# A second score buffer, a third P buffer, a softmax spread over three slots, and attention outputs sent through DRAM

## The chip, the cores and the metric

The kernel runs on the 8 cores of one Trainium2 chip. Every core runs the same program on its own part of the tokens, and the cores do not talk to each other. The metric is the device time of the slowest core, in microseconds (us). Three executions of the kernel before took 4620.53, 4625.01 and 4800.52 us; the median is 4625.01 us.

## What is computed

One transformer layer on x of shape 2 x 4096 x 2048: causal attention with low-rank queries and keys, a residual sum and a layer norm, then a feed-forward part (a shared MLP of 8192 inner columns plus a routed one of 1024), another residual sum and another layer norm. The part that the change touches is attention:

```python
q_nope = (q_c @ wq_up.T).reshape(bs, seq_len, NH, D_NOPE)      # NH = 16, D_NOPE = 128
q_pe   = (q_c @ wq_rope.T).reshape(bs, seq_len, NH, D_ROPE)    # D_ROPE = 64
kv_up  = (kv_c @ wkv_up.T).reshape(bs, seq_len, NH, D_NOPE + D_V)
scores = jnp.einsum('bqhd,bkhd->bhqk', q, k) * scale
scores = jnp.where(causal[None, None], scores, -jnp.inf)
probs  = jax.nn.softmax(scores.astype(jnp.float32), axis=-1)
out    = jnp.einsum('bhqk,bkhd->bqhd', probs, v)
return out.reshape(bs, seq_len, NH * D_V) @ wo.T
```

## The kernel before

A core has 1024 query tokens of one sequence, in 8 blocks of 128, spread so that block t (1 to 8) attends to the first t*512 keys. The program has five stages, with a barrier between them: A makes the queries and spills them to DRAM; B makes the compressed keys `kvc_bf` for all 4096 tokens; C is attention; D multiplies with `wo`, adds the residual and norms; E is the feed-forward part. The change lies in C, and in what D and E read.

**Stage C** loops over 16 heads. The work of one head `h` in one block `t` is called a slot. `emit_s` computes a slot, from t = 8 down to 1:

- TensorE computes the scores into two PSUM tiles `pa` of 1024 columns, used in turn. Every fill is 4 matmuls of 512 columns for 1024 keys: two with 128 rows (L775) and two with 64 rows (L779).
- ScalarE copies each full `pa` to `S_sb`, the one f32 score buffer (L792). VectorE copies the last 512 columns with the causal mask added (L799), then takes the row maximum (L810) and scales it to `smn` (L813).
- ScalarE computes the exponential from `S_sb` into a bf16 buffer `P2[u2]` with row sums (L819). There are two P buffers, used in turn over all slots, so this waits until the transposes out of the P of two slots ago have landed (L818).
- VectorE takes the reciprocal of the sum (L826) and scales P in place (L829).

The copies of slot t wait for the exponential of slot t+1 (L791, L798), since both use `S_sb`.

`emit_softmax` queues the transposes on SyncE (SP): for each slot, t DMA transposes of 128 x 512 from P into `Pt` (L850), then a wait until they have all landed (L851). Over a head that is 8+7+...+1 = 36 transposes. The transposes of a slot wait for its scaling (L839) and, from the second head on, for the matmuls of the head before that read the same part of `Pt` (L842): quarter `qd` of them after `qd`+1 groups of 4 key chunks.

`emit_pv` multiplies V with `Pt`: 48 matmuls on TensorE (L870, L872, L876) into PSUM `pO`, called PV here. It waits for all transposes of its head and until both `pa` tiles have been emptied (L858 to L861). VectorE then copies `pO` to its head's columns of `O_bf` in SBUF (L882). `emit_kbuild` and `emit_vbuild` make K and V of two heads at a time on TensorE, with ScalarE (L724) and VectorE (L751) emptying `pa`.

Each engine runs its instructions in the order in which the program emits them. The loop over heads emits for head `h`: slots 8 and 7, PV of head `h-1`, slots 6 to 1, the transposes of head `h`, and, after every odd head but the last, the K and V of the next pair. PV of the last head stands alone at the end. So PV of heads 1, 3, ..., 13 comes after a K/V build; PV of heads 0, 2, ..., 14 does not. In the program the `t`th slot's maximum, exponential and scaling stand together, before anything of slot t-1.

**Stage D** starts with three issues: `xsum` from `xo` (8 MB, SP, L1007) and, on the GpSimd queue (POOL), slices of `wo` (cast to bf16, L1016). For each of 16 output chunks and two halves of the tokens it runs 16 matmuls on `O_bf` (L1029) and adds the PSUM into `xsum` (L1042). Stage E reuses `O_bf` as its buffer `h_buf`.

Of the kernel before, what the change touches and what calls it, by code (L numbers as in the profile page):

```python
# [8 lines left out]
F32 = mybir.dt.float32  # L9
# [35 lines left out]
def build_nc(debug=False):  # L45
# [27 lines left out]
    qspn = nc.dram_tensor("qspn", [NH, 128, TOK], BF16, kind="Internal").ap()  # L73
    qspp = nc.dram_tensor("qspp", [NH, DR, TOK], BF16, kind="Internal").ap()

    dbg = {}
# [7 lines left out]
    with st:  # L84
# [3 lines left out]
        def sb(name, shape, dt):  # L88
            return st.enter_context(nc.sbuf_tensor(name, shape, dt))
# [359 lines left out]

        O_bf = sb("O_bf", [128, NH * TOK], BF16)  # L450
        stBC = ExitStack()
# [192 lines left out]
        with ExitStack() as stC:  # L644
            def sbC(name, shape, dt):
                return stC.enter_context(nc.sbuf_tensor(name, shape, dt))
            K2 = sbC("K2", [128, 2 * S], BF16)
            V2 = [sbC(f"V2_{i}", [128, 2 * S], BF16) for i in range(2)]
            wkg = [sbC(f"wkgC{i}", [128, NKC * 512], BF16) for i in range(2)]
            S_sb = sbC("S_sb", [128, S], F32)  # L650
            P2 = [sbC("P2_0", [128, S], BF16),
                  sbC("P2_1", [128, 7 * 512], BF16)]
            Pt = sbC("Pt", [128, NPT], BF16)
# [12 lines left out]
            s_qp = [pswd(), pswd()]  # L666
            s_wkg = [pswd(), pswd()]
            s_tp = sem("s_tpC")
            s_qfree = psem()
# [84 lines left out]

            def emit_s(h, slots, exp_at, scl_at, u2_of):
                u = h % 2
                hh = h % 2
                if slots[0] == 8:
                    s_paC[0].wait(ten)
                    s_paC[1].wait(ten)  # L760
                    s_qn[u].wait(ten)
                    s_qp[u].wait(ten)
                    s_sexp.wait(sca)
                    s_smax.wait(vec)
                    s_sscl.wait(sca)
                for t in slots:
                    qc0 = (t - 1) * 128
                    nun = (t + 1) // 2
                    for uu in range(nun):
                        width = min(1024, t * 512 - uu * 1024)  # L770
# [17 lines left out]
                        if moff > 0:  # L788
                            cov.wait(sca)
                            if t < 8:  # L790
                                sca.wait_ge(s_sexp.h, exp_at[t + 1])  # L791
                            i2 = sca.activation(S_sb[:, base:base + moff],  # L792
                                                pa[w][:, 0:moff], AF.Copy)
                            s_paC[w].inc(i2)
                        if uu == nun - 1:
                            cov.wait(vec)
                            if t < 8:
                                vec.wait_ge(s_sexp.h, exp_at[t + 1])  # L798
                            i2 = vec.tensor_tensor(  # L799
                                S_sb[:, base + moff:base + width],  # L800
                                pa[w][:, moff:width], masksb[:], ALU.add)
                            s_paC[w].inc(i2)
                    c = t - 1
                    gs = _gslot[0]
                    _gslot[0] += 1
                    u2 = gs % 2
                    u2_of[t] = u2
                    s_paC[0].wait(vec)
                    s_paC[1].wait(vec)
                    s_smax.inc(vec.reduce_max(smx[:, c:c + 1],  # L810
                                              S_sb[:, 0:t * 512], axis=AX))
# [4 lines left out]
                    s_smax.wait(sca)  # L816
                    if gs >= 2:
                        sca.wait_ge(s_tp.h, tp_count_after(gs - 2))  # L818
                    i = sca.activation(P2[u2][:, 0:t * 512],  # L819
                                       S_sb[:, 0:t * 512], AF.Exp,  # L820
                                       bias=smn[:, c:c + 1], scale=SCALE,
                                       accum_out=ssum[:, c:c + 1])
                    s_sexp.inc(i)
                    exp_at[t] = s_sexp.n
                    vec.wait_ge(s_sexp.h, exp_at[t])
                    s_sscl.inc(vec.reciprocal(srcp[:, c:c + 1],  # L826
                                              ssum[:, c:c + 1]))
                    s_sscl.wait(vec)
                    s_sscl.inc(vec.tensor_scalar(  # L829
                        P2[u2][:, 0:t * 512], P2[u2][:, 0:t * 512],  # L830
                        srcp[:, c:c + 1], 0.0, ALU.mult, ALU.add))
                    scl_at[t] = s_sscl.n

            _gslot = [0]

# [19 lines left out]
            def emit_pv(h, tp_q):  # L855
# [6 lines left out]
                for kc in range(32):  # L862
# [29 lines left out]
            for h in range(NH):  # L892
                g = h // 2
                if h % 2 == 0 and g + 2 <= 7:
                    load_wkg(g + 2)
                exp_at, scl_at, u2_of = {}, {}, {}
                emit_s(h, [8, 7], exp_at, scl_at, u2_of)
                if h >= 1:
                    emit_pv(h - 1, tpq[h - 1])
                emit_s(h, [6, 5, 4, 3, 2, 1], exp_at, scl_at, u2_of)  # L900
                tpq[h] = emit_softmax(h, scl_at, u2_of)
                if h % 2 == 1 and g + 1 <= 7:
# [4 lines left out]
            emit_pv(NH - 1, tpq[NH - 1])  # L907
            if debug:
                s_oev.wait(gps)
                i = gps.dma_start(dbg["d_obf"], O_bf[:])  # L910
                s_spill.inc(i, 16)
                s_spill.wait(gps)
            barrier()
# [3 lines left out]

        xsum = sb("xsum", [128, NDC * TOK], F32)
        st1 = sb("st1", [1, 512], F32)
        st2 = sb("st2", [1, 512], F32)  # L920
# [74 lines left out]
        with ExitStack() as stD:  # L995
            def sbD(name, shape, dt):
# [12 lines left out]
            s_ldxs.inc(i, 16)  # L1009
            wo_r = wo_.rearrange("(c p) o -> p c o", p=128)  # L1010

# [10 lines left out]
            for oc in range(NDC):  # L1022
                sl = oc % 3
                for tt in range(2):
                    w = tt % 2
                    s_evD[w].wait(ten)
                    s_wo[sl].wait(ten)
                    for ic in range(NDC):
                        i = ten.matmul(  # L1029
                            pd[w][:], wo_sl[sl][:, ic * 128:(ic + 1) * 128],  # L1030
                            O_bf[:, ic * TOK + tt * 512: ic * TOK + tt * 512 + 512],
                            start=(ic == 0), stop=(ic == NDC - 1))
# [24 lines left out]
        with ExitStack() as stE:  # L1057
            def sbE(name, shape, dt):
                return stE.enter_context(nc.sbuf_tensor(name, shape, dt))
            comb_bc = O_bf[:, 10240:10240 + TOK]  # L1060
            h_buf = O_bf
            gs = [sbE(f"gsE{i}", [128, 512], BF16) for i in range(2)]
# [14 lines left out]
            cc = sbR("cc", [128, 8], F32)  # L1077
            crow = O_bf[0:1, 9216:9216 + TOK]
            stR = ExitStack()
# [293 lines left out]
```

## Time and profile before

| | |
|---|---|
| median of three executions | 4625.01 us |
| the profiled execution, with launch | 4625.01 us |
| span of its slowest core (core 3) | 4624.0 us |
| spans of the other cores | 4551.3 to 4618.3 us |
| TensorE busy | 3377.5 us (73% of the span) |
| VectorE busy | 1548.7 us (33%) |
| ScalarE busy | 886.7 us (19%) |
| stage C, from the first scores to the last copy of `pO` | about 1083 to 2541 us of the span |
| stage D, its first issue | 2541.3 us |

Busy shares are averages over five stages with different limits. In stage C the useful view is the chain of waits, which names at each moment what the next step waited for, and the timeline of single instructions around the points where a head ends and the next begins. Times in the rows are us from the start of the span of core 3; durations are us unless marked ns. "SPq" is SyncE's own sequencer; a row "DMA Pt<-P" of the chain is one transpose from issue to landing.

### The profile page before, as it was taken

What the parts mean: (1) busy time and instruction counts of PE and PEld (TensorE: products, weight loads), DVE (VectorE), ACT (ScalarE), POOL (GpSimd) and SP (SyncE); (2) the same over time, 40 slices, a digit from 0 to 9 for tenths busy, and PEclk for the clock granted to TensorE, in tenths of its full rate; (3) what the DMA queues carried; (4) which work ended last, traced back from release to release, by engine and by line L of the source; (5) the groups of instructions that cost most, each with busy time, mean ns of one, the idle gap of its engine ahead of it and who ended that gap; (6) DMA issues with size and microseconds to landing.
All of it is one profiled execution on the core that took longest, in us unless ns stands there. A gap on an engine that the chain in (4) does not pass through costs nothing.

```text
span 4624.0 us, 39703 instructions; the slowest of 8 cores (4551.3 to 4624.0 us)
## 1 busy us (share of the span) xinstructions
PE 3377.5 (73%) x13690; PEld 1346.3 (29%) x13690; DVE 1548.7 (33%) x2223; ACT 886.7 (19%) x1040; POOL 296.6 (6%) x335
## 2 busy tenths in 40 slices
PE   3678746646756667567565764999999999999993
PEld 1223312212212123122121320344444444444430
DVE  1114524443444444444443133122122122222244
ACT  1111101113343433433443010000000000000011
POOL 0010000000000000000000100101111111111100
PEclk9989978876766666567675887999999999999996
DMA  7052252303222322322322814656856757756701
GB/s 109 0 71 30 20 76 38 49 8 61 55 61 56 66 49 52 76 56 49 62 52 57 133 13 55 57 71 55 90 69 61 82 71 66 87 70 63 89 4 73
DMA packets 749412, 273.25 MB, mean 59 GB/s; under 512 B 700961, under 2 KB 730145, under 8 KB 749218
## 3 DMA queue, kind: packets, MB, share of 16 engines
q0 software_dynamic: 421312, 171.20, 33.1%
q1 hardware_dynamic: 327906, 99.51, 9.7%
q8 instruction: 116, 1.90, 0.2%
q14 instruction: 78, 0.64, 0.1%
HBM read 344.80 MB, written 14.68 MB: 78 GB/s over the span
## 4 chain that ended last, share of the span: by engine, by line
PE 58%; DMA 12%; SPq 10%; DVE 9%; issue 5%; ACT 4%; another core or an unknown queue 1%; DVEq 0%; ACTq 0%; POOL 0%; POOLq 0%
PE pdnE L1266 11%; SPq L850 10%; PE pgE L1223 10%; PE puE L1231 9%; DMA Pt<-P 5%; PE ppeA L403 4%; PE pdD L1029 2%; PE paC L742 2%; DMA wgE<-sg 2%; PE pkvB L527 2%; PE paC L715 2%; PE pqcA L311 2%; DVE smx L810 2%; PE paC L775 2%; PE paC L779 2%
## 5 line engine op out<-in xcount | busy, mean ns | idle before, releaser
L775 PE MATMUL paC<-K,qnC 128*128 128x512 bf16 x576 | 304.4, 528 | 442.7 <-ACT S_sb L792 340.3
L1223 PE MATMUL pgE<-x1b,wgE 128*128 128x512 bf16 x2304 | 533.5, 386 | 34.6 <-DMA wgE<-sg 32.5
L1231 PE MATMUL puE<-x1b,wuE 128*128 128x512 bf16 x2304 | 520.8, 379 | 1.0 <-DMA wuE<-su 1.0
L1266 PE MATMUL pdnE<-O_bf,wdE 128*128 128x512 bf16 x2304 | 503.6, 382 | 23.7 <-issue 23.7
L819 ACT ACTIVATE P<-S_sb,smn 128x4096 bf16<-128x4096 f32 (+7 forms) x128 | 283.6, 2215 | 554.6 <-DVE smn L813 308.9
L1242 DVE CAST usE<-puE 128x512 bf16<-128x512 f32 x144 | 99.5, 691 | 867.0 <-ACT gsE L1238 507.2
L1238 ACT ACTIVATE gsE<-pgE 128x512 bf16<-128x512 f32 x144 | 86.0, 597 | 1411.6 <-PE puE L1231 1207.2
L810 DVE TENSOR_REDUCE smx<-S_sb 128x1 f32<-128x4096 f32 (+7 forms) x128 | 326.7, 2553 | 15.5 <-DVE S_sb L799 5.3
L1223 PEld LDWEIGHTS pgE<-x1b,wgE 128*128 128x128 bf16 x2304 | 228.0, 99 | 318.2 <-issue 55.6
L1266 PEld LDWEIGHTS pdnE<-O_bf,wdE 128*128 128x128 bf16 x2304 | 225.9, 98 | 301.4 <-issue 34.5
L779 PE MATMUL paC<-kr_bf,qpC 64*128 64x512 bf16 x576 | 305.8, 531 | 0.0
L1231 PEld LDWEIGHTS puE<-x1b,wuE 128*128 128x128 bf16 x2304 | 225.3, 98 | 273.5 <-issue 2.4
L792 ACT ACTIVATE S_sb<-paC 128x1024 f32<-128x1024 f32 (+1 forms) x256 | 228.6, 916 | 277.2 <-PE paC L779 262.8
L1289 DVE TENSOR_TENSOR xsum<-xsum,pdnE 128x512 f32<-128x512 f32 x256 | 175.9, 687 | 286.0 <-PE pdnE L1266 286.0
L775 PEld LDWEIGHTS paC<-K,qnC 128*128 128x128 bf16 x576 | 58.6, 102 | 649.0 <-issue 649.0
L715 PE MATMUL paC<-kvc_bf,wkgC 128*128 128x512 bf16 x512 | 145.1, 451 | 88.5 <-DVE S_sb L799 49.8
L403 PE MATMUL ppeA<-qc_bf,wrA 128*32 128x512 bf16 x768 | 170.9, 379 | 44.0 <-ACT qpef L415 44.0
L527 PE MATMUL pkvB<-xkB,wkd_sb 128*128 128x512 bf16 x512 | 137.2, 429 | 47.4 <-DMA xkB<-xf 47.4
L799 DVE TENSOR_TENSOR S_sb<-paC,masksb 128x512 f32<-128x512 f32 x128 | 87.9, 687 | 216.0 <-PE paC L779 216.0
L826 DVE RECIPROCAL srcp<-ssum 128x1 f32<-128x1 f32 x128 | 20.9, 163 | 405.9 <-ACT P L819 405.9
L1029 PE MATMUL pdD<-O_bf,woD 128*128 128x512 bf16 x512 | 112.9, 384 | 37.4 <-DMA woD<-wo 37.4
L545 PE MATMUL pstB<-sqB,ones_c 128*1 128x512 f32 x64 | 38.5, 687 | 137.1 <-ACT sqB L540 137.1
(188 smaller groups left out, 2898.1 us busy)
## 6 DMA issues: line engine op xcount, KB each, us to landing
wgE<-sg POOLq DMA_DIRECT2D x64, 512.0 KB, 9.4
wuE<-su POOLq DMA_DIRECT2D x64, 512.0 KB, 10.2
wdE<-sd POOLq DMA_DIRECT2D x64, 512.0 KB, 18.4
xkB<-xf POOLq DMA_DIRECT2D x8, 2048.0 KB, 16.8
Pt<-P SPq DMA_TRANSPOSE x576, 2.4
xsum<-xo SPq DMA_DIRECT2D x1, 8192.0 KB, 35.4
woD<-wo POOLq DMA_DIRECT2D x16, 512.0 KB, 6.7
out<-xsum SPq DMA_DIRECT2D x1, 8192.0 KB, 22.0
```

The lines of the kernel that those rows point to most:

```text
L403: i = ten.matmul(ppe[:, g * 512:(g + 1) * 512], wr_sl[sl][:, rc * DR + g * 32: rc * DR + g * 32 + 32], qc_bf[:, rc * TOK + tt * 512: rc * ...
L527: i = ten.matmul(pkv[u][:], wkd_sb[:, dc * KVR + rc * 128: dc * KVR + rc * 128 + 128], xk[sl][:, dc * 512:(dc + 1) * 512], start=(dc == 0) ...
L715: i = ten.matmul(pa[w][:, bk * 512:bk * 512 + 512], wkg[sl][:, rc * 512 + hh * 128: rc * 512 + hh * 128 + 128], kvc_bf[:, rc * S + tq * 10 ...
L775: ten.matmul(pa[w][:, bk * 512:bk * 512 + 512], qn_sl[u][:, qc0:qc0 + 128], K2[:, hh * S + o: hh * S + o + 512], start=True, stop=False)
L779: i = ten.matmul(pa[w][:, bk * 512:bk * 512 + 512], qp_sl[u][:, qc0:qc0 + 128], kr_bf[:, o: o + 512], start=False, stop=True)
L792: i2 = sca.activation(S_sb[:, base:base + moff], pa[w][:, 0:moff], AF.Copy)
L810: s_smax.inc(vec.reduce_max(smx[:, c:c + 1], S_sb[:, 0:t * 512], axis=AX))
L819: i = sca.activation(P2[u2][:, 0:t * 512], S_sb[:, 0:t * 512], AF.Exp, bias=smn[:, c:c + 1], scale=SCALE, accum_out=ssum[:, c:c + 1])
L850: s_tp.inc(syn.dma_start(dst, src, transpose=True), 16)
L1223: i = ten.matmul(pg[w][:], wg_sl[sl][:, dc * 128:(dc + 1) * 128], x1b[:, dc * TOK + tt * 512: dc * TOK + tt * 512 + 512], start=(dc == 0), ...
L1231: i = ten.matmul(pu[w][:], wu_sl[sl][:, dc * 128:(dc + 1) * 128], x1b[:, dc * TOK + tt * 512: dc * TOK + tt * 512 + 512], start=(dc == 0), ...
L1266: i = ten.matmul(pdn[w][:], wd_sl[dsl][:, oc * 128:(oc + 1) * 128], h_buf[:, ic2 * TOK + tt * 512: ic2 * TOK + tt * 512 + 512], start=(ic2 ...
```

## The change

1. `S_sb` becomes two buffers `S2`, slot t using `S2[t % 2]`; the copies of slot t now wait for the exponential of slot t+2, and those of slots 8 and 7 for none.
2. There are three P buffers instead of two, and the exponential waits for the transposes of three slots ago.
3. Within `emit_s`, the exponential of slot t+1 is emitted after the maximum of slot t, and the reciprocal and scaling of slot t+2 after that. After slot 1, the exponential of slot 1 and the scalings of slots 2 and 1 follow.
4. `O_bf` no longer exists in stages B and C. The copy of `pO` goes to one of two staging tiles `ostg`, and GpSimd's queue stores it (256 KB) to DRAM, `osp`. In stage D the queue waits for these stores and loads all of it (4 MB) into `O_sb`, ahead of the first `wo` slice; the first matmul waits for it. Stages D and E use `O_sb` in the place of `O_bf`.

The loop over heads still calls `emit_s` for slots 8 and 7, then `emit_pv` of the head before, then `emit_s` for slots 6 to 1.

```diff
-            S_sb = sbC("S_sb", [128, S], F32)
-            P2 = [sbC("P2_0", [128, S], BF16),
-                  sbC("P2_1", [128, 7 * 512], BF16)]
+            S2 = [sbC("S2_0", [128, S], F32),
+                  sbC("S2_1", [128, 7 * 512], F32)]
+            P2 = [sbC(f"P2_{i}", [128, S], BF16) for i in range(3)]
+            ostg = [sbC(f"ostg{i}", [128, TOK], BF16) for i in range(2)]
...
+                def emit_exp(t):
+                    c = t - 1
+                    gs = 8 * h + (8 - t)
+                    u2 = gs % 3
+                    u2_of[t] = u2
+                    sca.wait_ge(s_smax.h, smax_at[t])
+                    if gs >= 3:
+                        sca.wait_ge(s_tp.h, tp_count_after(gs - 3))
+                    i = sca.activation(P2[u2][:, 0:t * 512],
+                                       S2[t % 2][:, 0:t * 512], AF.Exp,
+                                       bias=smn[:, c:c + 1], scale=SCALE,
+                                       accum_out=ssum[:, c:c + 1])
+                    s_sexp.inc(i)
+                    exp_at[t] = s_sexp.n
+
+                def emit_scale(t):
+                    c = t - 1
+                    vec.wait_ge(s_sexp.h, exp_at[t])
+                    s_sscl.inc(vec.reciprocal(srcp[:, c:c + 1],
+                                              ssum[:, c:c + 1]))
+                    s_sscl.wait(vec)
+                    s_sscl.inc(vec.tensor_scalar(
+                        P2[u2_of[t]][:, 0:t * 512], P2[u2_of[t]][:, 0:t * 512],
+                        srcp[:, c:c + 1], 0.0, ALU.mult, ALU.add))
+                    scl_at[t] = s_sscl.n
...
-                            if t < 8:
-                                sca.wait_ge(s_sexp.h, exp_at[t + 1])
-                            i2 = sca.activation(S_sb[:, base:base + moff],
+                            if t <= 6:
+                                sca.wait_ge(s_sexp.h, exp_at[t + 2])
+                            i2 = sca.activation(SP[:, base:base + moff],
                                                 pa[w][:, 0:moff], AF.Copy)
...
-                            if t < 8:
-                                vec.wait_ge(s_sexp.h, exp_at[t + 1])
+                            if t <= 6:
+                                vec.wait_ge(s_sexp.h, exp_at[t + 2])
...
+                    smax_at[t] = s_smax.n
+                    if t + 1 <= 8 and (t + 1) in smax_at:
+                        emit_exp(t + 1)
+                    if t + 2 <= 8 and (t + 2) in exp_at:
+                        emit_scale(t + 2)
+                if slots[-1] == 1:
+                    emit_exp(1)
+                    emit_scale(2)
+                    emit_scale(1)
...
                 vec.wait_ge(s_pvq.h, PVQ0 + 8 * (h + 1))
-                s_oev.inc(vec.tensor_copy(O_bf[:, h * TOK:(h + 1) * TOK],
-                                          pO[:]))
+                if h >= 2:
+                    vec.wait_ge(s_osp[h % 2].h, s_osp[h % 2].n)
+                s_oev.inc(vec.tensor_copy(ostg[h % 2][:], pO[:]))
+                s_oev.wait(gps)
+                s_osp[h % 2].inc(
+                    gps.dma_start(osp[:, h * TOK:(h + 1) * TOK],
+                                  ostg[h % 2][:]), 16)
...
+            s_ldo = pswd()
+            s_osp[0].wait(gps)
+            s_osp[1].wait(gps)
+            s_ldo.inc(gps.dma_start(O_sb[:], osp), 16)
...
+                    if oc == 0 and tt == 0:
+                        s_ldo.wait(ten)
```

## Rows read from the trace of the kernel before

**Rows 1.** The page, chain that ended last: shares by engine, then by line.

```profile
PE 58%; DMA 12%; SPq 10%; DVE 9%; issue 5%; ACT 4%; another core or an unknown queue 1%; DVEq 0%; ACTq 0%; POOL 0%; POOLq 0%
PE pdnE L1266 11%; SPq L850 10%; PE pgE L1223 10%; PE puE L1231 9%; DMA Pt<-P 5%; PE ppeA L403 4%; PE pdD L1029 2%; PE paC L742 2%; DMA wgE<-sg 2%; PE pkvB L527 2%; PE paC L715 2%; PE pqcA L311 2%; DVE smx L810 2%; PE paC L775 2%; PE paC L779 2%
```

**Rows 2.** Windows, PV start to PV start: us; PE, PEld, DVE, ACT, POOL busy; clock; DMA.

```profile
2206.79:2284.65 77.86, 44.16 (x120) 11.94 (x121) 35.89 (x42) 32.68 (x32) 1.11 (x2) 0.61 0.33 66
2284.65:2390.78 106.13, 73.21 (x312) 31.63 (x313) 45.69 (x50) 40.78 (x40) 1.09 (x2) 0.73 0.26 49
2467.23:2529.80 62.57, 29.00 (x91) 9.15 (x92) 28.24 (x35) 22.47 (x24) 0.00 (x0) 0.61 0.36 76
```

**Rows 3.** Chain in order of time (start us, us, what): transposes, then TensorE.

```profile
2254.46 2.45 DMA Pt<-P
...
2259.62 2.44 DMA Pt<-P
...
2265.58 0.54 PE paC L779
```

**Rows 4.** Timeline (start, us, engine, line, tiles, idle before), head end without a build.

```profile
2262.14 0.72 ACT L819 ACTIVATE P<-S_sb,smn 128x512 bf16<-128x512 f32 x1 [3.90 <-DMA Pt<-P]
...
2269.46 0.69 DVE L799 TENSOR_TENSOR S_sb<-paC,masksb 128x512 f32<-128x512 f32 x1 [5.79 <-PE paC L779]
...
2283.60 0.69 DVE L799 TENSOR_TENSOR S_sb<-paC,masksb 128x512 f32<-128x512 f32 x1 [3.06 <-PE paC L779]
...
2284.65 0.59 PE L870 MATMUL pOC<-Pt,V 128*128 128x512 bf16 x1 [1.22 <-DVE S_sb L799]
```

**Rows 5.** Timeline, slots 8 and 7 after a K/V build, to PV's first matmul.

```profile
2192.39 4.42 DVE L810 TENSOR_REDUCE smx<-S_sb 128x1 f32<-128x4096 f32 x1
2196.92 0.15 DVE L813 TENSOR_SCALAR smn<-smx 128x1 f32<-128x1 f32 x1
2197.22 3.71 ACT L819 ACTIVATE P<-S_sb,smn 128x4096 bf16<-128x4096 f32 x1 [5.04 <-DVE smn L813]
...
2201.39 1.28 DVE L829 TENSOR_SCALAR P<-P,srcp 128x4096 bf16<-128x4096 bf16 x1
...
2205.74 0.69 DVE L799 TENSOR_TENSOR S_sb<-paC,masksb 128x512 f32<-128x512 f32 x1 [3.06 <-PE paC L779]
...
2206.79 0.59 PE L870 MATMUL pOC<-Pt,V 128*128 128x512 bf16 x1 [1.23 <-DVE S_sb L799]
```

**Rows 6.** Timeline, the same PV: first transposes, copy of `pO`, slot 6.

```profile
2210.25 2.69 SPq L850 DMA_TRANSPOSE Pt<-P  x2
...
2216.36 1.22 DVE L882 CAST O_bf<-pOC 128x1024 bf16<-128x1024 f32 x1 [0.62 <-PE pOC L876]
...
2220.54 0.69 DVE L799 TENSOR_TENSOR S_sb<-paC,masksb 128x512 f32<-128x512 f32 x1 [2.96 <-PE paC L779]
...
2224.86 0.15 DVE L813 TENSOR_SCALAR smn<-smx 128x1 f32<-128x1 f32 x1
```

**Rows 7.** Windows of TensorE alone: us, busy (matmuls), granted clock, DMA share, GB/s.

```profile
2186.20:2194.10 7.90, 7.82 (x24) 1.00 0.00 0
2206.79:2209.90 3.11, 3.11 (x8) 0.51 0.00 0
2260.20:2273.60 13.40, 12.97 (x24) 0.50 0.19 39
```

**Rows 8.** Chain, the wait at the start of stage D.

```profile
2541.88 35.30 DMA woD<-wo
```

**Rows 9.** DMA issues: out<-in, queue, count, KB each, median us to landing.

```profile
xsum<-xo SPq DMA_DIRECT2D x1, 8192.0 KB, 35.4
...
woD<-wo POOLq DMA_DIRECT2D x8, 512.0 KB, 7.0
...
qnC<-qspn POOLq DMA_DIRECT2D x14, 256.0 KB, 3.5
```

**Rows 10.** Windows inside stage D's first wait: columns as in rows 2.

```profile
2551.00:2556.00 5.00, 0.00 (x0) 0.00 (x0) 0.00 (x0) 0.00 (x0) 0.00 (x0) 0.50 0.97 244
```

More of the change, by code:

```diff
@@ L667, in build_nc @@
             s_wkg = [pswd(), pswd()]
+            s_osp = [pswd(), pswd()]
             s_tp = sem("s_tpC")
@@ L753, in emit_vbuild, with emit_s @@
                     s_paC[w].inc(i)
-            def emit_s(h, slots, exp_at, scl_at, u2_of):
+            def emit_s(h, slots, stt):
                 u = h % 2
                 hh = h % 2
+                smax_at, exp_at, scl_at, u2_of = stt
+                def emit_exp(t):
[22 more added lines that the diff above has]
+                    scl_at[t] = s_sscl.n
                 if slots[0] == 8:
@@ L796, in emit_s @@
                             cov.wait(vec)
-                            if t < 8:
-                                vec.wait_ge(s_sexp.h, exp_at[t + 1])
+                            if t <= 6:
+                                vec.wait_ge(s_sexp.h, exp_at[t + 2])
                             i2 = vec.tensor_tensor(
-                                S_sb[:, base + moff:base + width],
+                                SP[:, base + moff:base + width],
                                 pa[w][:, moff:width], masksb[:], ALU.add)
@@ L815, in emit_s @@
                         ALU.mult, ALU.add))
[L816 to L834, printed above, removed]
+                    smax_at[t] = s_smax.n
[7 more added lines that the diff above has]
+                    emit_scale(1)
             def emit_softmax(h, scl_at, u2_of):
@@ L895, in build_nc @@
                     load_wkg(g + 2)
-                exp_at, scl_at, u2_of = {}, {}, {}
-                emit_s(h, [8, 7], exp_at, scl_at, u2_of)
+                stt = ({}, {}, {}, {})
+                emit_s(h, [8, 7], stt)
                 if h >= 1:
                     emit_pv(h - 1, tpq[h - 1])
-                emit_s(h, [6, 5, 4, 3, 2, 1], exp_at, scl_at, u2_of)
-                tpq[h] = emit_softmax(h, scl_at, u2_of)
+                emit_s(h, [6, 5, 4, 3, 2, 1], stt)
+                tpq[h] = emit_softmax(h, stt[2], stt[3])
                 if h % 2 == 1 and g + 1 <= 7:
@@ L907, in build_nc @@
             emit_pv(NH - 1, tpq[NH - 1])
[L908 to L912, printed above, removed]
             barrier()
@@ L918, in build_nc @@
         xsum = sb("xsum", [128, NDC * TOK], F32)
+        O_sb = sb("O_sb", [128, NH * TOK], BF16)
         st1 = sb("st1", [1, 512], F32)
@@ L1009, in build_nc @@
             s_ldxs.inc(i, 16)
+            s_ldo = pswd()
+            s_osp[0].wait(gps)
+            s_osp[1].wait(gps)
+            s_ldo.inc(gps.dma_start(O_sb[:], osp), 16)
+            if debug:
+                s_ldo.wait(gps)
+                i = gps.dma_start(dbg["d_obf"], O_sb[:])
+                s_spill.inc(i, 16)
             wo_r = wo_.rearrange("(c p) o -> p c o", p=128)
@@ L1030, in build_nc @@
                             pd[w][:], wo_sl[sl][:, ic * 128:(ic + 1) * 128],
-                            O_bf[:, ic * TOK + tt * 512: ic * TOK + tt * 512 + 512],
+                            O_sb[:, ic * TOK + tt * 512: ic * TOK + tt * 512 + 512],
                             start=(ic == 0), stop=(ic == NDC - 1))
@@ L1059, in sbE @@
                 return stE.enter_context(nc.sbuf_tensor(name, shape, dt))
-            comb_bc = O_bf[:, 10240:10240 + TOK]
-            h_buf = O_bf
+            comb_bc = O_sb[:, 10240:10240 + TOK]
+            h_buf = O_sb
             gs = [sbE(f"gsE{i}", [128, 512], BF16) for i in range(2)]
@@ L1077, in build_nc @@
             cc = sbR("cc", [128, 8], F32)
-            crow = O_bf[0:1, 9216:9216 + TOK]
+            crow = O_sb[0:1, 9216:9216 + TOK]
             stR = ExitStack()
```

9 lines of the change are left out of this document (3 added, 6 removed).

## Prediction

> **What bounds the kernel now.** I read the page's chain first, to see which stages the change can touch. TensorE has most of it, but in the feed-forward part, which does not change. SP's transposes, with their landings, have 15% (SPq L850 and DMA Pt<-P) [rows 1]: that is stage C, and the change is there. Then the windows, from the start of one PV to the start of the next. Such a cycle takes 77.86 us without a K/V build and 106.13 us with one. No engine is full: in 77.86 us TensorE is busy 44.16, VectorE 35.89, ScalarE 32.68 [rows 2]. So a cycle is set by an order of waits, and I followed it in the chain and the timeline. It has three parts, here for the cycle that starts at 2206.79 [rows 5]:
>
> 1. *Opening*, PV's start to the first transpose of the next head: 2206.79 to 2210.25, 3.46 us [rows 5, 6]. P of slot 8 was scaled by 2202.67 (2201.39 + 1.28), and PV needs only to be through its first group.
> 2. *Transposes*, one after the other, to the last landing of slot 4. I call that moment T4: 2254.46 + 2.45 = 2256.91. That is 46.66 us. T3, the same for slot 3, is 2259.62 + 2.44 = 2262.06, so T3 - T4 = 5.15 us [rows 3].
> 3. *Head end*, T4 to the next PV: 2284.65 - 2256.91 = 27.74 us [rows 4]. The exponential of slot 1 starts at 2262.14, at T3, since P has two buffers. The scores of the next head's slot 8 are complete, with mask, at 2270.15, and its maximum and exponential follow. Slot 7 can't be copied before that exponential is done, and PV stands behind slot 7 on TensorE: mask of slot 7 at 2283.60, PV at 2284.65. The transposes themselves had ended long before. Slots 2 and 1 need, after T3, one issue more (1.28 us, from the 5.15 - 2.45 of slot 3 over two issues, less hand-offs) and two landings of 2.45, about 6.5 us: 2268.5, which is T4 + 11.6.
>
> **The change part by part.** The sum is made against the profiled execution: span 4624.0 us, its time 4625.01 us, which is also the median. One us is launch.
>
> *Head end, no build: a gain.* With three P buffers slot 1's exponential starts at T4, 5.15 us earlier. With two score buffers slot 7 no longer waits for slot 8's exponential. Up to slot 8's mask nothing else changes: it ran from T3 + 7.40 to T3 + 8.09 [rows 4], so now T4 + 7.4 to 8.1. TensorE goes straight on: it finishes slot 8 at T4 + 7.3, at 0.54 us a matmul in this part [rows 3]. Slot 7 is 14 matmuls (3.5 fills of 4). Its first two fills (8 matmuls) end at T4 + 11.6; its third needs the copy of the first, done by then, and the rest ends at T4 + 7.3 + 14 x 0.54 = T4 + 14.9. VectorE is free: slot 8's maximum (4.42 us [rows 5]) ends at T4 + 12.7. Mask and hand-off cost 1.1 us (2283.60 to 2284.65 [rows 4]), so PV starts at **T4 + 16.0**. That is behind the last transpose at T4 + 11.6, which becomes the next bound. Gain 27.74 - 16.0 = 11.7 us, for the 8 PVs with no build before them: **-94 us**.
>
> *Head end with a build.* The build, behind slot 1's exponential, also starts 5.15 us earlier. After it the matmuls are fast and slot 7 waits for VectorE: maximum and `smn` of slot 8 end at 2196.92 + 0.15 = 2197.07; mask 0.1 later; PV 1.05 after that, at 2198.2, where it was 2206.79 [rows 5]: 8.6 us. Gain 13.8 us, for 7 PVs: **-96 us**.
>
> *Opening: a loss.* The scaling of slot t+2 is emitted after the maximum of slot t. Slot 8's scaling is therefore emitted after slot 6's maximum, and slot 6 stands behind PV of the head before, on TensorE (its matmuls) and on VectorE (the copy of `pO`, L882). So the first transpose of a head, which overlapped PV, now waits for all of PV, the matmuls, copies and mask of slot 6, its maximum, and then reciprocal and scaling of slot 8. All of this is in the trace: PV starts at 2206.79, `pO` is copied at 2216.36, slot 6 is masked at 2220.54, its `smn` ends at 2225.01 [rows 5, 6]. Reciprocal and scaling take 1.7 us with hand-offs (the exponential of slot 8 ends at 2201.0 with its accumulator, the scaling at 2202.67 [rows 5]). First transpose at 2226.75: PV + 19.96 us instead of PV + 3.46. Nothing in it got cheaper: slot 6 ended on TensorE's work, not on the wait that the change removes. Loss 16.5 us in each of the 15 heads with a PV before them: **+248 us**. Head 0 has no PV, but waits for slots 7 and 6 where it waited for one exponential: two masks (0.69) and two maxima (3.9 and 3.3, as 4.42 us by width), less the exponential's 3.71, at slow matmuls; by the same steps about **+9 us**, between 5 and 12.
>
> *Transposes: nothing.* From slot 7 on the scalings stay ahead: slot 7's is done about 5.4 us after slot 8's (mask 0.7, maximum 2.8 by width, `smn`, 1.5), while slot 8's 8 transposes need over 10. With three P buffers the later exponentials wait for a landing and then have two slots' transposes as cover. Without that cover each slot would add its 1.5 to 4 us. Bounds -1 to +1 us a head.
>
> *TensorE's clock.* The 14 matmuls before a PV run at the lower level, granted 0.50 (1.2 GHz), for 13.40 us of near-unbroken work (12.97 busy) [rows 7]; the first 8 matmuls of that PV too, granted 0.51 for 3.11 us. After a build slot 8's matmuls run at 1.00. There the idle 8 us before slot 7 are gone in the new order, and only some 2 us lie between slot 7 and PV. I take these 7 PVs at full clock from the start, half of 3.11 us less: **-11 us**; nothing less is the other bound. For the 8 others I take the slow rows as they are. The Trainium skill, page "TensorE: Matmul & The Clock Gate", section "Part 1: The HAM clock gate (the "warmup" mystery)", says that sustained matmul activity releases the throttle. The 13.40 us at 0.50 disagree; a reader who goes by the page gets the first rival below.
>
> *Outputs through DRAM.* 16 stores of 256 KB: the nearest row is the load of 256 KB, 3.5 us [rows 9]. They start as PV ends, while SP now waits for slot 6, and `ostg` is free two heads later: 0, bound 1 us a head if a transpose is met. The added wait of GpSimd's queue for the copy holds up only the next loads of queries, due after slot 1. In stage D the first `wo` slice took 35.30 us [rows 8] and `xsum` 35.4 [rows 9], with the DMA engines full (share 0.97, 244 GB/s [rows 10]). `xsum` and three slices, 8.39 + 3 x 0.52 = 9.9 MB in 35.3 us, are 280 GB/s; at that rate 4.19 MB more take 15 us. But a `wo` slice alone takes 7.0 us for its 0.52 MB [rows 9], so its pieces are the slow ones in that mean, and large pieces cost less; the last store's landing (3.5) is hidden by `xsum`. I take **+12 us**, bounds +4 (only `O_sb` at half the rate, then `wo`) and +20 (one after the other, store first).
>
> Sum: -94 - 96 + 248 + 9 - 11 + 12 = **+68 us**, less a us or so by which slot 8's transposes were paced by PV's groups before: **+66**. 4624 + 66 + 1 = **4691**.
>
> **Rivals.**
>
> - *A: the matmuls of slots 8 and 7 run fast in the no-build head ends too.* For: TensorE's work there now runs on into PV with no gap of 6 us. Against: the row of 13.40 us at 0.50. Then slot 7 waits for slot 8's maximum as after a build, PV starts at T4 + 12.1 instead of 16.0, and saves 1.6: 8 x 5.5 = 44 us. 4647.
> - *B: the third P buffer does not bring slot 1 forward*, because of another wait in front of its exponential on ScalarE. For: each exponential now has a copy and an exponential before it that wait for transposes. Against: by the order above slot 2's exponential is free a slot earlier. It costs 5.15 x 15 = 77 us: 4768.
> - *C, the other side: slot 8's scaling does not wait for slot 6*, or that wait finds cover. Then openings stay at 3.46 and the head-end gains stand: 4691 - 248 - 9 = 4434. The change is worth something from the point where the opening grows by less than (94 + 96 + 11) / 15 = 13.4 us, against 16.5. For: 3 us a head decide the sign. Against: the emission order is fixed, and each engine keeps it.
> - *D: the change does nothing*, since both waits were covered: PV at T4 + 27.7, no loss either. The rows of the head end speak against it.
>
> **How the numbers follow.** My case 0.64, A 0.14, B 0.13, C 0.05, D 0.02, other 0.02. Mine itself spreads 25 us either way: -11 or 0 for the clock, 8 for stage D, 15 for a us a head. So 4666 to 4716. The range takes in A and stops there: 4642 to 4718. 2% of 4625 is 92 us, about what a measurement of this kernel can tell from no change. Slower by over 2% (from 4717.5): B and the edge of mine, 0.19. Faster by over 2%: C, 0.05. Within: 0.76.
>
> **What would show it.** In the new profile SP's first transpose of a head should start 20 us after PV's first matmul, behind slot 8's scaling; PV should start 16 us after T4; "ACT waits for DVE smn" should shrink and SP's wait for the scaling grow. Cycles should be near 82 us without a build and 107 with one. The last cycle, with no head end to gain on, should grow from 62.57 us [rows 2] to 79. Stage D's first matmul should start 47 us after its first issue. The forecast is wrong if openings are much under 20 us (cheaper slot 6), if the clock in the head ends is 1.00, or if the scalings of later slots come late.

## The result, and the profile after

The changed kernel is slower: 1.0235 times the kernel before, 95% interval 1.0199 to 1.027, some 109 us of 4625. That it is slower is clear; whether by more than 2% the interval leaves open. The ratio makes 4734 us; the profiled execution took 4722.11 us. Some executions of every version are some per cent longer, at a lower granted clock on one die or both: the ratios leave them out, and where one was profiled the rows below are from a core of the die that it spared. The slowest core is now core 6, with a span of 4721.1 us; the same core took 4605.1 before. The forecast was 4691 us, range 4642 to 4718: the direction was right, the time lies above the range, and the forecast loss of 66 us was two fifths too small.

The page of the changed kernel, chain that ended last (by engine, by line), answers to [rows 1]. L867 is the transpose, which was L850; its share has grown by a point.

```profile
PE 59%; SPq 11%; DMA 11%; DVE 9%; issue 4%; ACT 3%; another core or an unknown queue 1%; DVEq 0%; ACTq 0%; POOL 0%; POOLq 0%
PE pdnE L1294 11%; SPq L867 11%; PE puE L1259 9%; PE pgE L1251 9%; DMA Pt<-P 5%; PE ppeA L404 4%; DMA wuE<-su 3%; PE paC L810 3%; PE paC L806 2%; PE pdD L1057 2%; PE paC L744 2%; PE paC L717 2%; PE pkvB L527 2%; PE pqcA L312 2%; PE pOC L889 2%
```

Windows of core 6 from one PV's start to the next, with the columns of [rows 2] and at the same heads (the first holds no K/V build, the second one, the third is the last cycle):

```profile
2280.40:2364.00 83.60, 43.92 (x119) 12.10 (x122) 35.90 (x42) 32.59 (x33) 1.64 (x3) 0.58 0.31 65
2364.00:2474.20 110.20, 71.05 (x308) 31.68 (x314) 45.65 (x50) 40.41 (x41) 1.64 (x3) 0.74 0.24 49
2555.70:2633.90 78.20, 28.28 (x89) 9.15 (x92) 29.65 (x37) 24.89 (x26) 0.55 (x1) 0.59 0.31 64
```

The busy times are those of before; the waits between them differ. 77.86 us has become 83.60, 106.13 has become 110.20, and the last cycle went from 62.57 to 78.20. The forecast had 82, 107 and 79. The row with a build is the shortest of its kind: on core 6 these cycles take 110.2 to 118.3 us, 114.0 on average, where they took 106.7 before. First the opening, where the loss is. Timeline of core 6, PV's first matmul to the first transpose (start, us, engine, line, tiles), against [rows 5, 6]:

```profile
2280.39 0.59 PE L887 MATMUL pOC<-Pt,V 128*128 128x512 bf16 x1 [1.16 <-DVE S L830]
...
2290.41 1.23 DVE L901 CAST ostg<-pOC 128x1024 bf16<-128x1024 f32 x1 [6.12 <-PE pOC L893]
...
2294.24 0.69 DVE L830 TENSOR_TENSOR S<-paC,masksb 128x512 f32<-128x512 f32 x1 [2.61 <-PE paC L810]
...
2298.94 1.29 DVE L783 TENSOR_SCALAR P<-P,srcp 128x4096 bf16<-128x4096 bf16 x1
...
2300.35 3.82 SPq L867 DMA_TRANSPOSE Pt<-P  x3
```

SP starts at PV + 19.96 us. This PV comes after a K/V build, like that of [rows 5, 6]. P of slot 8 had been ready to be scaled since ScalarE ended its exponential, 2.6 us after PV's start; its scaling waits in VectorE's program behind the copy of `pO` and slot 6. Then the head end, which pays some of it back, against [rows 3, 4]. The first row is from the chain (slot 4's last transpose, landed at 2347.96 = T4), the others from the timeline:

```profile
2345.52 2.44 DMA Pt<-P
```

```profile
2348.05 0.72 ACT L770 ACTIVATE P<-S,smn 128x512 bf16<-128x512 f32 x1 [5.27 <-DMA Pt<-P]
...
2355.37 0.69 DVE L830 TENSOR_TENSOR S<-paC,masksb 128x512 f32<-128x512 f32 x1 [5.78 <-PE paC L810]
...
2362.93 0.69 DVE L830 TENSOR_TENSOR S<-paC,masksb 128x512 f32<-128x512 f32 x1 [2.09 <-PE paC L810]
...
2363.98 0.59 PE L887 MATMUL pOC<-Pt,V 128*128 128x512 bf16 x1 [1.16 <-DVE S L830]
```

Slot 1's exponential starts at T4, slot 8 is masked 7.4 us after T4, slot 7 at 15.0, and PV starts at T4 + 16.0, where it was T4 + 27.74. Slot 1's exponential no longer waits for slot 3's transposes, nor slot 7's copies for slot 8's exponential.

### The profile page after: what moved, and what is told of

Same layout as the page of the kernel before. It is cut to its first block, busy times and chain, and to the rows that moved or that the text cites. A ratio compares the mean times of both kernels' runs of the same rounds, so it can differ in the third digit from the quotient of the medians.

```text
span 4721.1 us, 39451 instructions; the slowest of 8 cores (4647.0 to 4721.1 us)
## 1 busy us (share of the span) xinstructions
PE 3356.3 (71%) x13453; PEld 1349.1 (29%) x13690; DVE 1548.9 (33%) x2223; ACT 885.1 (19%) x1040; POOL 306.2 (6%) x352
## 4 chain that ended last, share of the span: by engine, by line
PE 59%; SPq 11%; DMA 11%; DVE 9%; issue 4%; ACT 3%; another core or an unknown queue 1%; DVEq 0%; ACTq 0%; POOL 0%; POOLq 0%
PE pdnE L1294 11%; SPq L867 11%; PE puE L1259 9%; PE pgE L1251 9%; DMA Pt<-P 5%; PE ppeA L404 4%; DMA wuE<-su 3%; PE paC L810 3%; PE paC L806 2%; PE pdD L1057 2%; PE paC L744 2%; PE paC L717 2%; PE pkvB L527 2%; PE pqcA L312 2%; PE pOC L889 2%
## 5 line engine op out<-in xcount | busy, mean ns | idle before, releaser
L806 PE MATMUL paC<-K,qnC 128*128 128x512 bf16 x551 | 290.9, 528 | 394.1 <-ACT S L823 253.3
L1294 PE MATMUL pdnE<-O_sb,wdE 128*128 128x512 bf16 x2258 | 504.4, 383 | 26.2 <-issue 23.8
L770 ACT ACTIVATE P<-S,smn 128x4096 bf16<-128x4096 f32 (+7 forms) x128 | 283.2, 2213 | 541.5 <-DMA Pt<-P 539.4
L837 DVE TENSOR_REDUCE smx<-S 128x1 f32<-128x4096 f32 (+7 forms) x128 | 326.8, 2553 | 22.8 <-ACT S L823 8.2
L1294 PEld LDWEIGHTS pdnE<-O_sb,wdE 128*128 128x128 bf16 x2304 | 226.8, 99 | 303.8 <-issue 38.6
L823 ACT ACTIVATE S<-paC 128x1024 f32<-128x1024 f32 (+1 forms) x256 | 232.1, 917 | 390.6 <-PE paC L810 377.6
L830 DVE TENSOR_TENSOR S<-paC,masksb 128x512 f32<-128x512 f32 x128 | 88.4, 691 | 465.7 <-ACT P L770 283.9
L717 PEld LDWEIGHTS paC<-kvc_bf,wkgC 128*128 128x128 bf16 x512 | 57.1, 115 | 301.3 <-issue 266.0
L1057 PE MATMUL pdD<-O_sb,woD 128*128 128x512 bf16 x502 | 112.5, 385 | 41.7 <-DMA woD<-wo 41.2
```

What stands on the lines that cost most here:

```text
L717: i = ten.matmul(pa[w][:, bk * 512:bk * 512 + 512], wkg[sl][:, rc * 512 + hh * 128: rc * 512 + hh * 128 + 128], kvc_bf[:, rc * S + tq * 10 ...
L770: i = sca.activation(P2[u2][:, 0:t * 512], S2[t % 2][:, 0:t * 512], AF.Exp, bias=smn[:, c:c + 1], scale=SCALE, accum_out=ssum[:, c:c + 1])
L806: ten.matmul(pa[w][:, bk * 512:bk * 512 + 512], qn_sl[u][:, qc0:qc0 + 128], K2[:, hh * S + o: hh * S + o + 512], start=True, stop=False)
L823: i2 = sca.activation(SP[:, base:base + moff], pa[w][:, 0:moff], AF.Copy)
L837: s_smax.inc(vec.reduce_max(smx[:, c:c + 1], SP[:, 0:t * 512], axis=AX))
L1294: i = ten.matmul(pdn[w][:], wd_sl[dsl][:, oc * 128:(oc + 1) * 128], h_buf[:, ic2 * TOK + tt * 512: ic2 * TOK + tt * 512 + 512], start=(ic2 ...
```

## The experiments

Two theories of the loss were to be told apart: the place at which slot 8's scaling is emitted (mine), or traffic, of the transposes or of the outputs' way through DRAM. The runs then went on to price each part of the change and the terms that the forecast had missed.

### e1_flush: slots 8 and 7 finished before `pO` is copied

```diff
-                    if t + 1 <= 8 and (t + 1) in smax_at:
+                    if (t + 1) in smax_at and (t + 1) not in exp_at:
                         emit_exp(t + 1)
-                    if t + 2 <= 8 and (t + 2) in exp_at:
+                    if (t + 2) in exp_at and (t + 2) not in scl_at:
                         emit_scale(t + 2)
+                if slots[-1] == 7:
+                    emit_scale(8)
+                    emit_exp(7)
+                    emit_scale(7)
```

> The changed kernel, except that slots 8 and 7 are finished (scaling of 8, exponential and scaling of 7) within their own part of the program, ahead of the copy of pO and of slot 6. My theory (the late scaling of slot 8 is the loss): in the profile of the changed kernel slot 8's scaling ends 20.1 us after PV's start; here it should end at PV + 5.6 (maximum of slot 7 3.9, smn, reciprocal, scaling 1.3), so 14.5 us less in 15 heads, and some 8 us less in head 0: 225 us less than the changed kernel's 4734 (1.0235 of before), so about 4509, 0.975 of before. PV's start stays at T4 + 16. Rival (the loss is slower transposes or traffic of the DRAM path): it stays near 4734, since neither changes here.

Measured: 4509.69 us in its profiled execution, where 4509 was expected. That they agree is in part luck: on core 6 stage C, from slot 8's first maximum to the end of the last copy of `pO`, is 265 us shorter than in the changed kernel, not 225, and the rest of that execution was 52 us longer. Timed again for an interval:

> The kernel with slots 8 and 7 finished ahead of the copy of pO, timed again for an interval: 4510, 0.975 of before, by its profile (cycles of 67.8 and 95.9 us instead of 83.7 and 114.0). Rival (its one undisturbed time was lucky): above 0.985.

Measured: 0.9666 of before, 0.963 to 0.9702, a larger gain than the 0.975 expected, which lies outside the interval. The loss of 109 us becomes a gain of 154, and all of it comes from moving two scalings and one exponential forward. Not all of it is the opening, though: of the 265 us on core 6, openings and head 0 give 227, the transposes 25 (the query load of e2_qlate below no longer meets slot 7's landing), and the head ends with a build 11. Timeline of e1_flush, core 6, where PV's first matmul starts 0.25 us after the start of slot 7's maximum (the first row):

```profile
2093.88 3.88 DVE L837 TENSOR_REDUCE smx<-S 128x1 f32<-128x3584 f32 x1
...
2098.25 1.29 DVE L783 TENSOR_SCALAR P<-P,srcp 128x4096 bf16<-128x4096 bf16 x1
2099.66 3.81 SPq L871 DMA_TRANSPOSE Pt<-P  x3
```

SP starts at PV + 5.5. Over the run the cycle without a build is 67.8 us on average (starts of slot 7's maximum in successive heads, head 0 left out), 83.7 in the changed kernel; with a build 95.9 against 114.0.

### e7_scale8: slot 8's scaling alone

```diff
                 if slots[-1] == 7:
                     emit_scale(8)
-                    emit_exp(7)
-                    emit_scale(7)
```

(against e1_flush)

> The changed kernel, except that only the scaling of slot 8 stands ahead of the copy of pO; slot 7's exponential and scaling stay late. Theory: slot 8's transposes start at PV + 5.6 and end 11.6 later, at PV + 17; slot 7's scaling comes at PV + 25 and SP waits some 8 us for it. Cycles 6 to 7 us shorter than in the changed kernel, 100 us in all with head 0: near 4630. Rival (only the first transpose counts): as with both slots finished, near 4509.

Measured: 4636.33 us, a single time, level with before. The first transpose starts early and SP then waits for the next P. Chain of core 0, the landing of slot 8's last transpose and the scaling of slot 7:

```profile
2115.13 2.95 DMA Pt<-P
...
2128.43 1.17 DVE P L783
...
2129.71 1.19 SPq L869
```

From 2118.08 to 2129.71 SP is idle, 11.6 us where 8 was expected. So it is not the first transpose alone that counts, but all P that SP can consume before slot 6 is ready.

### e5_old_order: the new buffers in the old order

```diff
-                    if t + 1 <= 8 and (t + 1) in smax_at:
-                        emit_exp(t + 1)
-                    if t + 2 <= 8 and (t + 2) in exp_at:
-                        emit_scale(t + 2)
-                if slots[-1] == 1:
-                    emit_exp(1)
-                    emit_scale(2)
-                    emit_scale(1)
+                    emit_exp(t)
+                    emit_scale(t)
```

> The buffers and the DRAM path of the change, but maximum, exponential and scaling of a slot in the order of the kernel before. Theory: the opening is 3.5 us again; slot 1's exponential comes at T4 (-5.15 us in 15 heads), but slot 7's copies stand behind slot 8's exponential on ScalarE's own order, so the second score buffer brings nothing: head end 22.6 us. 4625 - 77 + 10 for the DRAM path = 4558, up to 4590 if the query load falls on a landing as in the changed kernel. Rival (the buffers free both waits without the new order): 8.6 us less in 15 heads, 4430.

Measured: 4592.07 us, a single time, at the upper end of what was expected. The query load does fall on landings here, mostly on slot 5's: in the chain of core 2 the excess of the slots' last landings over 2.44 us adds up to 27.0. This run tells what the lagged order was good for. Timeline of core 2, ScalarE in a head end: slot 8's exponential, then at once the copies of slot 7.

```profile
2153.55 3.71 ACT L770 ACTIVATE P<-S,smn 128x4096 bf16<-128x4096 f32 x1 [5.04 <-DVE smn L840]
...
2157.26 1.92 ACT L823 ACTIVATE S<-paC 128x1024 f32<-128x1024 f32 x2
```

The second score buffer is free, but the copies stand behind the exponential in ScalarE's program, and slot 7's maximum starts 13.9 us after slot 8's (7.6 in the changed kernel, 14.1 before). The second score buffer frees nothing as long as the order keeps the wait.

### e3_two_p: two P buffers instead of three

```diff
-                    u2 = gs % 3
+                    u2 = gs % 2
...
-                    if gs >= 3:
-                        sca.wait_ge(s_tp.h, tp_count_after(gs - 3))
+                    if gs >= 2:
+                        sca.wait_ge(s_tp.h, tp_count_after(gs - 2))
```

> The changed kernel with two P buffers used in turn instead of three, the score buffers as changed. Theory: slot 1's exponential waits for slot 3's transposes again, T3 instead of T4, 5.15 us later in 15 heads: 77 us more than the changed kernel, near 4811; PV starts at T3 + 16. Rival (the third P buffer brings nothing, the gain at the head's end is the score buffers' alone): unchanged, 4734.

Measured: 4790.32 us, a single time, 68 us over the changed kernel's profiled execution and 21 under what was expected. Chain and timeline of core 6: slot 4's transposes land at 2259.76, slot 3's at 2264.97, and slot 1's exponential goes with the second.

```profile
2257.32 2.44 DMA Pt<-P
2262.52 2.45 DMA Pt<-P
```

```profile
2265.06 0.72 ACT L770 ACTIVATE P<-S,smn 128x512 bf16<-128x512 f32 x1 [3.98 <-DMA Pt<-P]
```

That decides rival B of the prediction: the third buffer does bring slot 1 forward. From slot 8's scaling to slot 1's exponential it is 51.8 us on average, against 48.2 with three: 3.6 us, not 5.2. The rest is the next experiment's matter: with two buffers the query load falls 10 us behind slot 7's last transpose, and the landings in the chain of core 6 are 7.9 us over 2.44 each in all, where they are 32.8 in the changed kernel.

### e2_qlate: the query load after the last transpose

```diff
                 if h + 2 < NH:
+                    gps.wait_ge(s_tp.h, tpq[h][0])
                     load_q(h + 2)
```

> The changed kernel, except that the queries of head h+2 are loaded only when all transposes of head h have landed. In the trace of the changed kernel the last transpose of slot 7 takes 4.1 to 5.6 us to land instead of 2.45 in every head, and the query load (256 + 128 KB) is issued in that moment. My theory (that load is what it meets): all landings of slot 7 at 2.45, about 2.3 us less in each of 16 heads, 35 us less: 4734 - 35 = 4699, 1.016 of before. Rival (the long landing comes from the chip's other traffic or from the stores of the outputs): no change, 4734.

Measured: 1.0136 of before, 1.0095 to 1.0177, where the changed kernel has 1.0235: 46 us less, more than the 35 expected, with intervals that make both possible. In the changed kernel this is what slot 7's last transpose meets. The timeline of GpSimd's queue on core 6, and the chain, slots 8, 7 and 6:

```profile
2319.63 0.54 POOL L695 DMA_DIRECT2D qnC<-qspn  x1 [26.87 <-PE paC L810]
2320.16 0.53 POOL L696 DMA_DIRECT2D qpC<-qspp  x1
```

```profile
2309.49 2.45 DMA Pt<-P
2319.96 4.11 DMA Pt<-P
2331.17 2.46 DMA Pt<-P
```

The load waits for TensorE to finish slot 1's scores, which it does at the same place of every head. 14 of the 16 heads have a load behind them, and in exactly these 14 slot 7's last landing on core 6 takes 4.1 to 5.6 us. Before, the place was as fixed, but another: the load was issued 18.8 to 20.0 us after slot 7's last transpose (core 6, heads 1 to 13), and met a landing only now and then. What moved is mostly the transposes. Against PV's start the load comes 3 us earlier than before (39.7 us on average, 43.0 before), but slot 7's last transpose 16 us later (40.0, 24.0 before): that is the late opening. In e1_flush, with the same buffers and an early opening, the load comes 3.0 to 6.4 us after that transpose, and one of the 14 landings of slot 7 is long (3.02 us). On core 6 the excess over 2.44 us adds up to 7.7 us over all slots' last landings in the chain before, and to 32.8 us after. On core 0 it is 31.7 us after and 0.7 us with the late load, whose chain there reads, for slots 8, 7 and 6:

```profile
2148.76 2.45 DMA Pt<-P
2159.20 2.45 DMA Pt<-P
2168.35 2.45 DMA Pt<-P
```

On core 0 stage C is 49 us shorter with the late load: 30 of it in the transposes, 10 in the head ends with a build, 9 in the openings. Whether the load has to do with the last two is not shown; both also move with TensorE's clock.

### e4_dram_only: only the outputs through DRAM

```diff
-                s_oev.inc(vec.tensor_copy(O_bf[:, h * TOK:(h + 1) * TOK],
-                                          pO[:]))
+                if h >= 2:
+                    vec.wait_ge(s_osp[h % 2].h, s_osp[h % 2].n)
+                s_oev.inc(vec.tensor_copy(ostg[h % 2][:], pO[:]))
+                s_oev.wait(gps)
+                s_osp[h % 2].inc(
+                    gps.dma_start(osp[:, h * TOK:(h + 1) * TOK],
+                                  ostg[h % 2][:]), 16)
...
+            s_ldo.inc(gps.dma_start(O_sb[:], osp), 16)
```

> The kernel before with only the fourth part of the change: outputs of attention through staging tiles and DRAM, one load of 4 MB at the start of stage D. From the traces, the first matmul of stage D comes 8 to 10 us later. In the old order the store starts while slot 8's and slot 7's transposes run: if it delays one landing by 2 us as the query load does in the changed kernel, 30 us more. Theory: between +10 (4635, 1.002) and +40 (4665, 1.009), nearer to the first as the store's direction is out of SBUF. Rival (the DRAM path is the main loss of the change): +90 or more, 1.02.

Measured: 1.003 of before, 0.9999 to 1.0061, at most 28 us, and best read as about 14. DMA issues of core 4:

```profile
osp<-ostg POOLq DMA_DIRECT2D x16, 256.0 KB, 2.8
O_sb<-osp POOLq DMA_DIRECT2D x1, 4096.0 KB, 20.3
```

The stores land in 2.8 us and leave the transposes alone: the excess of the landings in the chain is 9.9 us, 10.2 on the same core before.

### e6_flush_qlate: both repairs

e1_flush with the wait of e2_qlate. It was expected before e1_flush had been timed again, so its 0.975 is too high for the same reason; what it tests is the difference.

> The changed kernel with both repairs: slots 8 and 7 finished ahead of the copy of pO, and the queries of head h+2 loaded only after the last transpose of head h. In the kernel with the first repair alone the transposes from slot 8's scaling to slot 1's exponential already take 46.7 us (48.2 in the changed kernel, 46.3 with late loads alone), since the load no longer falls on a landing. So the second repair adds at most 0.4 us a head, 7 us: 4503 to 4510, 0.975 of before. Rival (the two gains add up, 225 + 45 us): 4465.

Measured: 0.9672 of before, 0.9628 to 0.9716, the same as e1_flush (0.9666). The 45 us of the rival would show. Where slots 8 and 7 are finished early, the load no longer meets a landing that matters, and the second repair has nothing left to repair.

### e8_warm: TensorE kept busy before the scores

```diff
+            def warm_burst(hp):
+                s_oev.wait(ten)
+                ten.wait_ge(s_tp.h, tp_count_after(8 * hp + 3))
+                for _ in range(28):
+                    ten.matmul(pO[:, 0:512], kvc_bf[:, 0:128],
+                               kvc_bf[:, 0:512], start=True, stop=True)
...
+                        if t == 8 and uu == 2 and h % 2 == 1:
+                            warm_burst(h - 1)
```

(against e6_flush_qlate; the same call stands before the third fill of the K build)

> The kernel with both repairs and, at every head end, 28 idle matmuls of 128 rows x 512 columns into pO (free at that time, and overwritten by PV), started when slot 5's transposes have landed, ahead of the third fill of slot 8 or of the K build. It prices TensorE's clock at the head end. Theory: the level there is set by what TensorE did before; after the burst the scores of slots 8 and 7 run at the full clock, slot 7's maximum starts 11.9 us after slot 1's exponential instead of 15.7 in the 8 head ends without a build, and in the 7 with one it is always the short form (41.5 instead of 41.5 to 47.8): 31 + 14 = 45 us less than the kernel with both repairs: near 4450, 0.957 of before. Rival (the score matmuls, half of them of 64 rows, run at 1.2 GHz there whatever precedes): no gain, 4491, or some us more for the burst.

Measured: 0.9644 of before, 0.9626 to 0.9663, the lowest ratio of this study, about 10 to 15 us below the two above; 45 was expected. The intervals overlap, so the ratios alone do not show a gain. Core 0, a head end without a build: the granted clock of the scores (windows of TensorE: us, busy, clock, DMA share, GB/s), then slot 1's exponential and slot 7's maximum in the timeline.

```profile
2266.00:2276.00 10.00, 7.50 (x24) 1.00 0.39 79
```

```profile
2264.84 0.72 ACT L779 ACTIVATE P<-S,smn 128x512 bf16<-128x512 f32 x1 [5.33 <-DMA Pt<-P]
...
2276.64 3.88 DVE L848 TENSOR_REDUCE smx<-S 128x1 f32<-128x3584 f32 x1
```

The mechanism is as expected: 11.8 us from slot 1's exponential to slot 7's maximum instead of 15.7, so the same scores run at the upper level (granted 1.00, where it was 0.50) when the burst of 128-row matmuls stands before them. It holds in 6 of 8 such head ends of core 0. The windows on core 0 shrink by 2.5 us (67.8 in e6_flush_qlate to 65.3) without a build and 1.9 (95.5 to 93.6) with one: 15 x 2.2 = 33 us. Why the time of the slowest core fell by only a third of that was not looked into; the two versions were also timed on different chips.

## Why the prediction was right in its direction and too low

Point by point. The first column of measured values is of core 6, the slowest after; it is also the core on which stage C grew most. There it took 1453.6 us before, from slot 8's first maximum to the start of the last copy of `pO` (1085.0 to 2538.6), and 1559.5 after (1085.1 to 2644.6): +106 us, where the steps of the prediction make +54. The other seven cores grew by 79 to 91 us. The measured values are sums over the heads, after less before, on the same cores, and rounded.

| step | forecast, us | core 6, us | mean of 8 cores, us |
|---|---|---|---|
| opening, 15 heads | +248 - 11 | +249 | +244 |
| head 0 | +9 | +10 | +10 |
| head end without a build, 8 | -94 | -95 | -95 |
| head end with a build, 7 | -96 | -79 | -87 |
| transposes, first of a head to T4, 15 | 0 | +19 | +15 |
| pacing by PV | -2 | in the row above | in the row above |
| last PV | 0 | +1 | 0 |
| stage D's first wait | +12 | +8 | +12 |
| to stage D's first matmul | +66 | +114 | +99 |

**Opening: right, and it was the decisive step.** 19.96 us was forecast, less 1.6 after a build for the clock. Measured on core 6, the first transpose starts 20.4 us after PV on average without a build before it and 19.8 with one; that the row above has 19.96 too is chance, since it comes after a build. e1_flush confirms the cause.

**Head end without a build: right to a tenth.** T4 + 16.0, in all 8 of them, which also answers rival D. e3 and e5 confirm both halves, the third P buffer and the order that frees slot 7.

**The failed step: "Transposes: nothing", bounds -1 to +1 us a head.** It asked only whether each P would be ready. It did not ask what else runs while SP transposes, nor where that falls once the transposes start 16 us later against PV: the query load, released by TensorE's scores of slot 1, now lands on slot 7's last transpose, in all 14 heads that have one. The stretch from slot 8's scaling to slot 1's exponential is 48.2 us on average in 15 heads, where 46.9 was forecast; e2_qlate brings it to 46.3 (core 0) and the kernel down by about a hundredth. The term is +19 us on core 6 and +15 on average, where 0 and at most 15 stood in the forecast. Taken out of the changed kernel, the collision gives 31 us by the landings of core 0 and 46 by the ratios; that is more, since the forecast's example head, with 46.66 us, held a small collision and some pacing already (25 issues at 1.28 and 5 turns at 2.6 make 45.0). The prediction wrote that the query loads are "due after slot 1", which was true and not enough: when they are issued was the question. None of the three signs named there of a wrong forecast occurred.

**TensorE's clock: mis-sized in two terms, together 27 us on core 6 and 15 on average.** Of the 48 us missing at stage D's first matmul on core 6 it is the larger part; of the 33 missing on average the transposes are, by a little (17 with the pacing). I credited 11 us for PVs at full clock after a build. It happened at one of seven heads on core 6: in the others slot 8's scaling still ends 19.8 to 20.7 us after PV's start, against 17.9 in that one, and these seven openings are 10 us over the forecast. Even the PV at 2474.17, behind scores at 1.00, fell back: its first 3.8 us have a granted clock of 0.65. And the gain of the head end with a build, forecast at 13.8 us, is 11.3 on average on core 6, since the level there changes from head to head. Windows of TensorE on core 6, from slot 1's exponential to PV, three head ends with a build (us, busy, granted clock, DMA share, GB/s):

```profile
2432.50:2474.20 41.70, 35.63 (x205) 0.94 0.10 20
2235.20:2280.40 45.20, 40.04 (x205) 0.80 0.09 18
2034.40:2082.50 48.10, 42.89 (x204) 0.75 0.16 28
```

At 41.7 us, counted from T4, the head end gains what was forecast: before, the same one took 56.1 us on core 6, 14.4 more. That is reached only where the clock is near 1. The forecast took the clock of one head end [rows 5] for all. Against [rows 7], a stretch without a build is unchanged: 13 us of scores at the lower level.

```profile
2350.00:2363.00 13.00, 11.92 (x22) 0.50 0.25 51
```

So rival A did not happen by itself; e8 shows what it takes, and that the price of the scores' clock, 3.9 us a head end, was right.

**Stage D: right on average.** From the start of the last copy of `pO` to stage D's first matmul it is 41.0 us on core 6 (33.0 on the same core before); over the 8 cores it is 39.1 to 49.4, 44.4 on average, against 32.8 before. Chain of core 6: the last store, then the first `wo` slice with the load of `O_sb` ahead of it, against [rows 8].

```profile
2646.39 6.57 DMA osp<-ostg
...
2654.14 31.27 DMA woD<-wo
```

The store is not hidden, as I had it, but takes 6.57 us. The `wo` slice with 4 MB ahead of it takes 31.27 us, and took 31.00 on this core before without them: on core 6 the load itself costs next to nothing. Why, is open.

**Rival C, the other side.** Its mechanism did not occur by itself, but e1_flush brings it about: the opening is 5.5 us, 2.0 more than before, and the kernel gains 3.3%. The break-even, an opening that grows by 13.4 us, left out head 0, the transposes, the last PV and stage D. With all terms as measured on core 6, it is about 9 us by my estimate, (95 + 79 - 10 - 19 - 1 - 8) / 15.

## What to carry to other kernels

When a computation is spread over several steps of a loop, look at what other work is emitted between those steps: on engines that run in order, a finish that slips behind a foreign block (here PV and the next slot) costs that whole block, and more buffers can't pay it back. Draining the pipeline before such a block kept the buffers' gain and turned 2.35% slower into 3.3% faster. And when a step moves within the iteration, look at the transfers that other engines release at a fixed place of it: a load that used to fall between two landings can come to fall on one, in every iteration.

## What was not expected of the hardware

- One transpose of 128 x 512 lands in 2.45 us alone, and in 4.1 to 5.6 us with a load of 256 + 128 KB issued within a microsecond of it (14 heads of core 6). A store of 256 KB out of SBUF near the transposes left no such mark (e4).
- TensorE's granted clock stays at 0.50 through 13 us of scores with 11.9 us busy, half of them matmuls of 64 rows, and has risen to 1.00 before the end of PV (from 2284.60 on for the PV at 2280.39), or of a burst of 128-row matmuls (0.54 is the mean over PV's first 4.2 us, below). Once at 1.00, the same scores keep it for the 10 us shown in e8. The runs do not tell whether the rows, or the small gaps between fills, hold it down.

```profile
2280.40:2284.60 4.20, 4.20 (x12) 0.54 0.00 0
```
